# A mixer, attention and feed-forward kernel: squares summed inside the mixer, decays scanned in place, values times probabilities in column tiles

### What is the reference?

```python
# x: 8 sequences of 128 tokens, 256 wide
x = x + mixer(lora(x))            # per-sequence adapter, then a gated state-space mixer
x = x + ffn(attention(x))         # windowed attention over a paged cache, then a quantised FFN

# mixer: 32 heads of 64, inner width 2048
decay = exp(-exp(a_log))
states = states * decay + x_t * b_t              # a scan over 128 tokens
y = (states . c_t + x_t * D) * silu(z_t)
y = (y - mean(y)) * rsqrt(var(y) + eps) * gamma + beta
out = y @ W_out.T

# attention: 8 query heads on 4 key/value heads of 32, 256 candidate keys per sequence
p = softmax(where(allowed, q.k / 16, -inf))
out = (p @ v) @ Wo.T

# ffn: both operands of both products rounded to a grid
h = gelu(bitlinear(x, w1)); out = bitlinear(h, w2)
```

### What does the change do?

Three things are done. The squares of `y_T` are taken per pair inside the mixer by ScalarE, and VectorE adds them over the groups into `sqs`; the pass behind the mixer, with GpSimd's folds, is gone, and TensorE sums the rest over partitions with two short products a batch. The decays are loaded per pair of sequences for all four heads, scanned in place, and one of the four scans of a group stands between pairs. In the attention loop the values are the weights and the probabilities stream through, each key/value head in its own 32 output partitions; the row sums come from the same products with ones as weights, so the exponentials keep no sum, the result is already transposed, and its transposes and their eviction are gone; VectorE takes a 128x256 reciprocal and one product.

```diff
@@ loads
-            for h in range(GH): dec_b[:, h, :] <- dec_d[g*GH + h]          # after all scans of the group
+                for p in range(NP):
+                    sp.wait_ge(s_g, g * B + (2 * p - 2))
+                    sp.dma_start(dec[:, p, :, :],
+                                 dec_d[bass.ds(g * GH, GH), 2 * p:2 * p + 2, :].rearrange("h b t -> h (b t)").partition_broadcast(P)
+                                 ).then_inc(s_dec_in[p], 16)
@@ gpsimd
-            def channel_sums(n):
-                pool.wait_ge(s_ysq, n + 1)
-                for k, c in enumerate((8, 4, 2)):
-                    ...
-                    nc.gpsimd.tensor_tensor(ysq[:, 0:c, :], ysq[:, 0:c, :], ysq[:, c:2 * c, :], ALU.add).then_inc(s_fold, 1)
-                ...
-                nc.gpsimd.tensor_tensor(sqs[:, n % 2, :], ysq[:, 0, :], ysq[:, 1, :], ALU.add).then_inc(s_sqs, 1)
@@ scalar, in the mixer and behind it
+            def squared(g, p):
+                act.wait_ge(s_gate, g * NP + p + 3)
+                act.wait_ge(s_sqs, g * NP + p + 3)
+                nc.scalar.activation(ysq[:, p % 2, :].rearrange("p (i n) -> p i n", i=2),
+                                     y_T[:, bass.ds(g * 2, 2), p * PT:(p + 1) * PT], ACT.Square).then_inc(s_ysq, 1)
...
                     nc.scalar.activation(sz[:, p % 2, :], bank[:, 1, :], ACT.Silu).then_inc(s_sz, 1)
+                    if p >= 2:
+                        squared(g, p - 2)
...
                     evict(g, 1, 1)
+                    squared(g, 2)
                     high_xz(g)
-                    for u in range(2, 8):
+                    evict(g, 1, 2)
+                    evict(g, 1, 3)
+                    squared(g, 3)
+                    for u in range(4, 8):
                         evict(g, 1, u)
-                nc.scalar.activation(ysq[:], y_T[:, :, n * T:(n + 1) * T], ACT.Square).then_inc(s_ysq, 1)
@@ scalar, attention
-                    nc.scalar.activation(nwt[:, s, sl], nwt[:, s, sl], ACT.Exp, bias=nb[:, s, h:h + 1], scale=SM_SCALE,
-                                         accum_out=esum[:, s, h:h + 1]).then_inc(s_exp, 1)
+                    nc.scalar.activation(nwt[:, s, sl], nwt[:, s, sl], ACT.Exp, bias=nb[:, s, h:h + 1],
+                                         scale=SM_SCALE).then_inc(s_exp, 1)
...
-                    nc.scalar.copy(oT[:, 1 - s, :, :].rearrange("p k n -> p (k n)"), bank[:, 0, 0:DM]).then_inc(s_ote, 1)
@@ vector, mixer
-                    nc.vector.tensor_tensor_scan(decay[:, h, :], dec_b[:, h, :], eye, 0.0, ALU.mult,
-                                                 ALU.add).then_inc(s_scan, 1)
+                    of = dec[:, p, :, :].rearrange("p h n -> p (h n)")
+                    nc.vector.tensor_tensor_scan(of, of, eye, 0.0, ALU.mult, ALU.add).then_inc(s_scan, 1)
...
+                    nc.vector.tensor_tensor(sqs[:, p, :], sqs[:, p, :], ysq[:, p % 2, :], ALU.add).then_inc(s_sqs, 1)
...
                     if p:
                         finish(p - 1)
+                    if p == 1:
+                        scans(g, 0, 3, 4)
+                    if p >= 2:
+                        squares_added(p - 2)
...
-                    scans(g, 1, 0, 2)
+                    scans(g, 1, 0, 1)
                     low_xz(g)
-                    scans(g, 1, 2, GH)
+                    scans(g, 1, 1, 2)
+                    squares_added(2)
+                    scans(g, 1, 2, 3)
+                    squares_added(3)
@@ vector, attention
-                    nc.vector.reciprocal(ersum[:, t, :], esum[:, t, :]).then_inc(s_dve, 1)
...
-                        nc.vector.tensor_tensor(o_heads[:, c], pv_heads[:, c, c], sums[:, c].unsqueeze(3).broadcast_to([P, 2, 2, HD]),
-                                                ALU.mult).then_inc(s_o, 1)
+                    nc.vector.reciprocal(rsum, bank[:, 7, 2 * T:4 * T]).then_inc(s_dve, 1)
+                    dve.wait_ge(s_dve, step.next())
...
+                    nc.vector.tensor_tensor(oT[:, t, :, :].rearrange("p e n -> p (e n)"), bank[:, 7, 0:2 * T], rsum,
+                                            ALU.mult).then_inc(s_o, 1)
@@ tensor, projection: square_sum(n) moves ahead of turned(n - 1)
-                nc.tensor.matmul(bank[:, n % 2 * 3, 0:1], sqs[:, n % 2, :], ones[:, 0:1], start=True, stop=True).then_inc(s_ss, 1)
+                pe.wait_ge(s_sqs, NG * NP + n // 2 + 1)
+                for i in range(2):
+                    at = i * PT + n % 2 * T
+                    last = nc.tensor.matmul(bank[:, n % 2 * 3, 0:1], sqs[:, n // 2, at:at + T], ones[:, 0:1], start=i == 0, stop=i == 1)
@@ tensor, attention: attended(n) and its calls are gone
-                for h in range(AH):
-                    vs = slice(P + h // 4 * 2 * HD, P + (h // 4 + 1) * 2 * HD)
+                for to in range(2):
                     for hf, v in enumerate((kv_old, kv_new)):
-                        last = nc.tensor.matmul(bank[:, 7, h * 2 * HD:(h + 1) * 2 * HD],
-                                                tr[:, n % 2, (2 * h + hf) * P:(2 * h + hf + 1) * P],
-                                                v[:, n, vs], start=hf == 0, stop=hf == 1)
+                        for g in range(AG):
+                            rows = slice(g * HD, (g + 1) * HD)
+                            of = v[:, n, P + g * HD:P + (g + 1) * HD] if to == 0 else ones[:, 0:HD]
+                            last = nc.tensor.matmul(
+                                bank[rows, 7, to * 2 * T:(to + 1) * 2 * T].rearrange("p (e t) -> p e t", e=2), of,
+                                tr[:, n % 2, g * 512:(g + 1) * 512].rearrange("p (e f t) -> p f e t", e=2, f=2)[:, hf],
+                                start=hf == 0, stop=hf == 1)
```

More of the change, by code:

```diff
@@ L125, in build @@
         bw = sb("bw", [P, DM])
+        sqs = sb("sqs", [P, NP, 2 * PT])
         kvl = sb("kvl", [P, B], I32)
@@ L173, in build @@
         s_alog, s_dec, s_dec0, s_decd = sems("alog dec dec0 decd")
-        s_dec_in = [sem(f"s_dec_in{h}") for h in range(GH)]
+        s_dec_in = [sem(f"s_dec_in{p}") for p in range(NP)]
         s_hi, s_wbc, s_wxz, s_wbh, s_wxh = sems("hi wbc wxz wbh wxh")
@@ L191, in build @@
         s_ang, s_sin = sems("ang sin")
-        s_ysq, s_fold, s_sqs, s_ss, s_var, s_std = sems("ysq fold sqs ss var std")
+        s_ysq, s_sqs, s_ss, s_var, s_std = sems("ysq sqs ss var std")
         s_wout, s_x1, s_x1t, s_x1e = sems("wout x1 x1t x1e")
@@ L203, in build @@
         s_kt, s_kte, s_klo, s_sc, s_max, s_nb, s_exp = sems("kt kte klo sc max nb exp")
-        s_pt, s_pte, s_pv, s_o, s_ot, s_ote = sems("pt pte pv o ot ote")
+        s_pt, s_pte, s_pv, s_o = sems("pt pte pv o")
         s_ao, s_aoe, s_xq, s_xt, s_xte = sems("ao aoe xq xt xte")
@@ L219, in sb1 @@
             return sb(name, shape, dt, phase1)
-        dec_b = sb1("dec_b", [P, GH, B * T])
+        dec = sb1("dec", [P, NP, GH, PT])
         wbc = sb1("wbc", [P, KD, 512])
@@ L231, in build @@
         bcT = sb1("bcT", [P, 4, TOK])
-        decay = sb1("decay", [P, GH, B * T])
         gT = sb1("gT", [P, 2, 2, GH, T])
@@ L237, in build @@
         ysum = sb1("ysum", [P, 2 * PT])
+        ysq = sb1("ysq", [P, 2, 2 * PT])
         zero = sb1("zero", [P, KD])
@@ L269, in build @@
         tr = y_flat[:, 0:2 * DI].rearrange("p (s n) -> p s n", s=2)
-        ysq = sb("ysq", [P, FT, T])
-        sqs = sb("sqs", [P, 2, T])
         rows = sb("rows", [P, 2, DM])
@@ L297, in build @@
         nb = sb("nb", [P, 2, AH])
[L298 to L301, removed]
+        rsum = y_flat[:, 14592:14848]
+        oT = y_flat[:, 15104:15616].rearrange("p (s e n) -> p s e n", s=2, e=2)
         amax = sb("amax", [P, 2, B])
@@ L308, in build @@
         w1q = sb("w1q", [P, KD, FF], BF16)
-        w2q = ysq[:, 0:8, :].rearrange("p c t -> p (c t)").bitcast(BF16).rearrange("p (c n) -> p c n", c=FFT)
+        w2q = sqs[:, 0:2, :].rearrange("p a n -> p (a n)").bitcast(BF16).rearrange("p (c n) -> p c n", c=FFT)
         wss = sb("wss", [P, 2])
@@ L375, in _ @@
             sp.wait_ge(s_decd, 16)
-            for h in range(GH):
-                sp.dma_start(dec_b[:, h, :], dec_d[h].rearrange("b t -> (b t)").partition_broadcast(P)
-                             ).then_inc(s_dec_in[h], 16)
+            for p in range(NP):
+                sp.dma_start(dec[:, p, :, :], dec_d[0:GH, 2 * p:2 * p + 2, :].rearrange("h b t -> h (b t)").partition_broadcast(P)
+                             ).then_inc(s_dec_in[p], 16)
             with sp.Fori(1, NG) as g:
@@ L394, in _ @@
             sp.dma_start(w1, d["w1"]).then_inc(s_w1in, 16)
+            sp.wait_ge(s_sqs, NP + NG * NP)
             sp.dma_start(w2, d["w2"]).then_inc(s_w2in, 16)
@@ L410, in _ @@
             nc.gpsimd.memset(zero[:], 0.0).then_inc(s_zero, 1)
+            for p in range(NP):
+                nc.gpsimd.memset(sqs[:, p, :], 0.0).then_inc(s_sqs, 1)
             pool.wait_ge(s_zero, 1)
@@ L536, in shifted @@
```

(99 more changed lines are left out.)

### What did one profiled run look like?

The page is one execution under the profiler, slowest core; times in us unless marked ns, Lnnn a source line. Parts: engine busy times, 40 slices in busy tenths (PEclk is TensorE's granted clock), DMA queues, the critical chain, the costliest instruction groups (busy, mean ns, idle before and its releaser), DMA issues.

```text
span 519.6 us, 9586 instructions
## 1 busy us (share of the span) xinstructions
PE 464.0 (89%) x3515; PEld 387.0 (74%) x3522; DVE 354.5 (68%) x688; ACT 243.6 (47%) x499; POOL 159.0 (31%) x147
## 2 busy tenths in 40 slices
PE   5999999799999999999999988979981698999874
PEld 2479888689888898898988976758860587777752
DVE  0787598884755957658468467786766758788555
ACT  0253343334443444344343335343632689899921
POOL 0675999600000000000000038988835830000000
PEclk9899999999999999999999999989996599999977
DMA  7466114132151131511400053011001110000000
GB/s 258 178 166 256 42 41 161 40 120 84 41 199 40 53 149 40 191 51 41 161 0 0 3 181 126 20 44 47 11 21 32 50 34 2 12 11 12 12 10 31
DMA packets 14619, 38.64 MB, mean 74 GB/s; under 512 B 2869, under 2 KB 6457, under 8 KB 14208
## 3 DMA queue, kind: packets, MB, share of 16 engines
q1 hardware_dynamic: 13184, 35.98, 19.7%
q0 software_dynamic: 1408, 2.33, 1.9%
HBM read 36.96 MB, written 2.23 MB: 75 GB/s over the span
## 4 chain that ended last, share of the span: by engine, by line
PE 62%; DVE 14%; ACT 13%; issue 6%; DMA 2%; POOL 1%; SPq 1%; DVEq 0%; ACTq 0%; POOLq 0%
PE bank L1371 6%; PE bank L1351 6%; PE bank L1419 5%; PE bank L1353 5%; PE bank L1354 5%; PE bank L1386 4%; ACT nwt L783 3%; PE bank L1400 3%; PE bank L1399 3%; PE bank L1398 3%; PE bank L1387 3%; PE bank L1388 3%; PE bank L1410 2%; PE bank L1452 2%; PE bank L1613 2%
## 5 line engine op out<-in xcount | busy, mean ns | idle before, releaser
L544 POOL TENSOR_TENSOR ysq<-ysq 128x1024 f32<-128x1024 f32 (+2 forms) x24 | 34.8, 1452 | 212.1 <-ACT ysq L698 210.9
L937 DVE TENSOR_TENSOR_SCAN decay<-dec_b,con 128x1024 f32<-128x1024 f32 x32 | 73.5, 2339 | 0.5 <-DMA dec_b<-dec_scratch 0.5
L977 DVE TENSOR_TENSOR ysum<-bank,xd 128x512 f32<-128x512 f32 x32 | 22.1, 691 | 64.5 <-PE bank L1419 34.3
L635 ACT COPY bcT<-bank 128x512 f32<-128x512 f32 x64 | 37.5, 588 | 56.8 <-PE bank L1354 56.8
L1452 PE MATMUL bank<-woutT,y_T 128*128 128x257 f32 x256 | 58.8, 384 | 0.0
L665 ACT ACTIVATE sz<-bank 128x512 f32<-128x512 f32 x32 | 19.1, 598 | 77.5 <-PE bank L1388 68.5
L1452 PEld LDWEIGHTS bank<-woutT,y_T 128*128 128x128 f32 x256 | 48.8, 193 | 8.9 <-issue 2.5
L1351 PE MATMUL bank<-h0hi,wbc_hi 128*128 128x512 f32 x128 | 51.6, 403 | 3.7 <-DVE wbc_lo L948 3.1
L1353 PE MATMUL bank<-h0lo,wbc_hi 128*128 128x512 f32 x128 | 50.0, 390 | 0.0
L965 DVE TENSOR_TENSOR gT<-bank,decay 128x512 f32<-128x512 f32 x64 | 40.9, 683 | 13.1 <-PE bank L1371 12.8
L1354 PE MATMUL bank<-h0hi,wbc_lo 128*128 128x512 f32 x128 | 49.8, 389 | 0.0
(11 more groups left out here) (244 smaller groups left out, 1097.1 us busy)
## 6 DMA issues: line engine op xcount, KB each, us to landing
dec_b<-dec_scratch SPq DMA_DIRECT2D x32, 512.0 KB, 4.9
wbc<-in_wbc SPq DMA_DIRECT2D x8, 512.0 KB, 3.5
wxz<-in_wxz SPq DMA_DIRECT2D x8, 512.0 KB, 3.5
woutT<-in_woutT SPq DMA_DIRECT2D x1, 2080.0 KB, 11.3
x<-in_x SPq DMA_DIRECT2D x2, 512.0 KB, 4.8
kv_new<-in_w SPq DMA_DIRECT2D x1, 1024.0 KB, 7.7
w_in<-in_w SPq DMA_DIRECT2D x1, 1024.0 KB, 9.7
newkv_scratch<-kvrow SPq DMA_DIRECT2D x8, 128.0 KB, 1.7
```

What stands on the lines that cost most here:

```text
L937: nc.vector.tensor_tensor_scan(decay[:, h, :], dec_b[:, h, :], eye, 0.0, ALU.mult, ALU.add).then_inc(s_scan, 1)
```

### How long did it take before?

| | before |
|---|---|
| time, median of 3 | 522.46 us (520.43 to 523.25) |
| the profiled execution, its time / its span | 521.69 / 519.6 us |
| TensorE busy | 464.0 us (89%) |
| VectorE busy | 354.5 us (68%) |
| ScalarE busy | 243.6 us (47%) |
| GpSimd busy | 159.0 us (31%) |
| mean granted TensorE clock | 0.957 |

### Did it help?

The kernel now needs 1.2% more time.

The changed kernel takes 528.16 us (median of 7 runs, 525.33 to 529.52) where the kernel before takes 520.43 us beside it: a ratio of 1.0121, 95% interval 1.0088 to 1.0155. It is slower, by 1.2%.

| stage | before | after | difference |
|---|---|---|---|
| to the mixer's end | 302.4 us | 312.6 us | +10.2 |
| projection, norm, query/key/value | 99.2 us | 87.2 us | -12.0 |
| attention and FFN loop, to the span's end | 118.0 us | 126.7 us | +8.7 |
| span | 519.6 us | 526.5 us | +6.9 |

What follows compares the result with a forecast made beforehand. The prediction took TensorE to bound the mixer, late normalised rows to hold TensorE in the projection, and ScalarE to be full in the attention loop. 522.5 + 1 - 6 - 12 = 505.5; it predicted 505 us, range 496 to 514.

Steps and rivals of the forecast that it cites:

- perhaps 0.4 us: Attention loop: VectorE gains a 128x256 reciprocal, put at perhaps 0.4 us, within a net gain of 1.5 us a batch.
- small delays at the ends of the groups only: Mixer: added squares on ScalarE and additions on VectorE find room, TensorE's work stays; +1 us.
- The projection: Projection stage: squares and GpSimd folds go; most of TensorE's 5.6 us wait and some of the start return; -6 us.
- The column tiles: Attention loop: four column tiles overlap on TensorE, so the product falls from 3.79 to an estimated 2.5 us.
- The reads of accumulators and the eviction: Attention loop, ScalarE: eight heads give back about 1.0 us, the dropped eviction 0.38, its waits about 0.4 a batch.
- the rival named: Attention loop: column tiles don't overlap, product takes 7.0 us, TensorE adds about 2 a batch; 529 us; chance of slower 0.05.

### Why was the prediction wrong?

It forecast 505 us, range 496 to 514, as +1 us in the mixer, -6 in the projection and -12 in the attention loop; measured were +10.2, -12.0 and +8.7 us of span, and a median of 528.16 us.

- **The main cause: the reciprocal in the attention loop.** The prediction gave VectorE's new 128x256 reciprocal "perhaps 0.4 us", for which it named no row, and set the batch by ScalarE and TensorE alone. It takes 1.751 us, in each of eight batches. It also stands in the chain that closes the loop (quantising of the hidden layer, reciprocal, product, transposes, hidden layer, GELU), so all of it counts: over five rounds a batch went from 11.87 to 13.67 us. With a copy of 0.419 us in its place, which leaves the division out, the kernel took 515.06 us instead of 528.16, and the loop 113.3 us instead of 126.7 (before: 118.0). The failed step is that one term, and the path: no wait behind VectorE was counted.
- **The second cause: a meeting with GpSimd in the mixer.** The step "small delays at the ends of the groups only" failed. In the second group GpSimd multiplies a 128x4096 tile for 7.48 us; VectorE's scan beside it took 9.11 us instead of 2.28, the new addition of squares 2.83 instead of 0.69, and TensorE waited 7.0 and 3.5 us. With GpSimd's multiply and folds in pieces of 128x256, the changed kernel took 515.03 us, and its mixer ended at 300.6 us instead of 312.6; the kernel before in such pieces ended its mixer at 299.5. So the predicted +1 us is about the price of the added work, and the stall the rest. Moving the scan back to the group's end gave only 2.3 us, so it is not the scan's place alone.
- **The projection: right in kind, half in size.** Its term was sized by 5.6 us of waits for the normalised rows. The stage shrank by 12.0 us: TensorE was busy 79.78 of the 80 us from 290 us on, where it had been busy 72.18, and GpSimd fell from 55.49 to 21.88 us there; what the folds and what the squares had held was not tried apart. With the squares and scans alone, and the old attention loop, the kernel took 518.80 us against 522.82.
- **The column tiles: right, but of no use to a round.** The product fell from 3.79 to 1.93 us a batch (estimated 2.5). 32 instructions in 1.93 us are 0.060 us each, against 0.22 us for one of 256 columns on the whole array. In the five full rounds the product stands in the chain neither before nor after, so this gain did not shorten them.
- **The reads of accumulators and the eviction: gone, but worth less.** The exponentials with their table loads fell from 40.06 to 34.10 us in the loop, 0.75 us a batch where 1.0 was estimated. Even with the cheap copy a round took 11.98 us, no less than the 11.87 of before: the chain then went over VectorE's quantising and copy and then the row maxima or the transposes, and no longer over the exponentials. The loop was 4.7 us shorter in all, not 12, nearly all of it ahead of its first GELU.
- **The sum and the rival named.** The loop's terms for ScalarE and VectorE, 1.0 + 0.38 + 0.4 - 0.4, make about 1.4 us a batch, where 1.5 was written. The route named for a slower outcome, column tiles that don't overlap at 529 us, was not taken. That the measured 528.16 us came so close to that figure is chance: the time ended slower by another route.

Put together, what was good in the change and what stood in its way were measured in one kernel: squares and scans in the mixer, GpSimd in pieces and the old attention loop took 508.06 us, a ratio of 0.9707 to the kernel before. What stays open: 2.7 of the 13.4 us that the reciprocal cost the loop, for which the lower clock is a likely but not separated cause, and what made the loop with the copy shorter ahead of its first GELU.

### What carries over to other kernels?

Before work is moved to an engine with idle time, ask which chain closes the loop and whether the new instruction stands in it; a share of 70% says nothing on that. An operation whose kind has only been seen on 8 columns has no price at 256: find a row at that size or give it a wide bound. Where VectorE and GpSimd work at the same time, look for the longest GpSimd instruction before adding VectorE work beside it, and cut it into pieces if VectorE feeds the bottleneck.

### What did the runs show of the hardware?

- **A reciprocal is dear per column.** 128x8, read from SBUF, took 196 ns in the kernel before, and 128x256, read from PSUM, took 1751 ns here: 6.3 ns for each further column, if the place of the input counts for little. A copy of the same 128x256 took 419 ns. The Trainium skill, "VectorE: DVE Perf Modes", section "First, the fixed hardware budget", says that the reciprocal is made by an iterative divide with a repeat count of 8; the trace agrees in kind, four times the time of a copy.
- **In the meetings seen here VectorE waited out a GpSimd instruction whole, if both its inputs lay in SBUF.** Beside the 7.48 us multiply a scan took 9.11 us; in the kernel before, the held product ended at 89.18 us, just behind the multiply's end at 88.63. A VectorE addition with one input in PSUM took its usual 0.68 us in the same stretch, beside the fold of 6.39 us. In pieces of about 1.1 us GpSimd took longer (17.44 us for the multiply), and VectorE's scan 3.52 us. The Trainium skill, "SBUF — State Buffer", section "Who interferes with whom", says that a VectorE instruction with two SBUF inputs contends with a GpSimd instruction that reads SBUF, that the port pair they share is an exclusive lock, and that the order of issue decides who blocks; the trace agrees with these numbers.
- **A wait of TensorE was followed by a lower clock.** It stood for 3.66 us in the round shown, and for 26.3 us in the loop's seven waits behind the division. In the round shown the granted clock then was 0.50 (1.2 GHz) for about 3.4 us, and eight transposes took 1.71 us instead of 0.87. Giving it a little work in the gap did not help: with the FFN's input moved behind other transposes the mean clock of three rounds was 0.81, against 0.85 over five rounds of the changed kernel.
